# Root scaling of the first seven node groups moved to ScalarE, weights applied by one VectorE operation per group

### Which function is being tuned?

```python
messages = (x[src] + edge_msg) * edge_weight[:, None]
agg = jax.ops.segment_sum(messages, dst, num_segments=n)
combined = (1.0 + gin_eps) * x + agg
h = jax.nn.relu(combined @ W1n + b1n) @ W2n + b2n
out = h + x
out = out * jax.lax.rsqrt(jnp.mean(out * out, axis=-1, keepdims=True) + RMS_EPS) * rms_w
# and outside: x = x + out
```

### What does the change do?

The groups 0 to 6 are finished in three pieces instead of one. VectorE takes the reciprocal of group `s-4` as before. ScalarE multiplies the four blocks of this group by the reciprocals, in place, at the end of its step. VectorE multiplies the whole group (128x512) by the weights, broadcast over the four blocks, one step later, between the combine and the reciprocal. Groups 7 to 12 are finished as before.

```diff
+            SHARED = 7
...
+                def scale_out(e):
+                    act.wait_ge(inverse, e + 1)
+                    for g in range(G):
+                        out = row(e * G + g)
+                        ins = nc.scalar.activation(out, out, ACT.Copy, scale=norm[:, 2, e % 4, g:g + 1])
+                    ins.then_inc(out_scaled, 1)
+
                 for s in range(GROUPS + 4):
                     if live(s - 3):
                         square(s - 3)
...
                     if live(s - 3):
                         root(s - 3)
+                    if 0 <= s - 4 < SHARED:
+                        scale_out(s - 4)
...
-                def finish(e):
+                def invert(e):
                     n = blocks(e)
                     v.wait_ge(rms_ready, e + 1)
                     nc.vector.reciprocal(norm[:, 2, e % 4, 0:n], norm[:, 1, e % 4, 0:n]).then_inc(inverse, 1)
+
+                def weigh_out(e):
+                    v.wait_ge(out_scaled, e + 1)
+                    nc.vector.tensor_tensor(h_of(e), h_of(e), rmsw_b[:, :].unsqueeze(1).broadcast_to((128, G, D)), ALU.mult).then_inc(normed, 1)
+
+                def finish(e):
+                    n = blocks(e)
                     v.wait_ge(inverse, e + 1)
...
                 for s in range(GROUPS + 5):
                     if live(s):
                         combine(s)
+                    if 0 <= s - 5 < SHARED:
+                        weigh_out(s - 5)
                     if live(s - 4):
+                        invert(s - 4)
+                    if live(s - 4) and s - 4 >= SHARED:
                         finish(s - 4)
                     if live(s - 3):
                         mean_square(s - 3)
```

More of the change, by code:

```diff
@@ L714, in build @@
             (h_turned, weighted, combined, hidden_ps, hidden_ready, mlp_ps, out_ready,
-             squared, ms_ready, rms_ready, inverse, normed, y_ready, stored) = split_sems(
+             squared, ms_ready, rms_ready, inverse, out_scaled, normed, y_ready, stored) = split_sems(
                 "h_turned weighted combined hidden_ps hidden_ready mlp_ps out_ready "
-                "squared_out ms_ready rms_ready inverse normed_out y_ready stored_out", st)
+                "squared_out ms_ready rms_ready inverse out_scaled normed_out y_ready stored_out", st)
             G = 4
```

### Where does the old version spend its time?

How to read it: one execution, slowest core, us unless ns; L and a number is a source line. 1 busy time by engine, 2 the same in 40 slices (tenths; PEclk the granted TensorE clock), 3 DMA queues, 4 the chain that set the end, 5 groups by cost and what they waited for, 6 DMA issues and landing times. The chain is left out here.

```text
span 1333.7 us, 35685 instructions
## 1 busy us (share of the span) xinstructions
PE 1066.1 (80%) x12783; PEld 821.8 (62%) x12783; DVE 913.6 (69%) x4058; ACT 644.2 (48%) x1755; POOL 759.5 (57%) x754
## 2 busy tenths in 40 slices
PE   0546888888888888888888888888888888888886
PEld 0525666666666666666666666666666666666663
DVE  7956676676667667676766676676667667666658
ACT  7754444444444444444444445444444444444525
POOL 1153665656666666665666666556656565555445
PEclk9997999999999999999999999899999999999988
DMA  5063334333433433333343333333333433332174
GB/s 193 36 224 101 112 115 121 104 107 115 121 115 112 122 102 111 114 120 114 106 130 99 113 115 121 98 112 114 119 115 114 121 100 106 113 117 77 31 269 159
DMA packets 57741, 156.99 MB, mean 118 GB/s; under 512 B 16051, under 2 KB 23398, under 8 KB 57184
## 3 DMA queue, kind: packets, MB, share of 16 engines
q1 hardware_dynamic: 33776, 104.43, 23.6%
q0 software_dynamic: 22784, 47.07, 13.3%
q10 hardware_dynamic: 1008, 3.21, 0.7%
HBM read 147.95 MB, written 6.70 MB: 116 GB/s over the span
## 5 line engine op out<-in xcount | busy, mean ns | idle before, releaser
L1110 POOL DMA_INDIRECT arena<-node_rows,idx x712 | 715.0, 1004 | 473.1 <-ACT arena L1283 161.6
L1283 ACT ACTIVATE arena<-bank 128x294 f16<-128x294 f32 x900 | 328.7, 422 | 510.6 <-remote 273.3
L1351 DVE SCALAR_TENSOR_TENSOR arena<-iota_h,hi_f,bank 128x49 f32<-128x49 f32 x900 | 184.8, 261 | 367.9 <-PE bank L1151 268.8
L1186 PE MATMUL bank<-arena 128*128 128x294 f16 x900 | 217.4, 313 | 113.0 <-ACT arena L1283 56.2
L1273 ACT ACTIVATE arena<-bank 128x512 f32<-128x512 f32 x405 | 223.0, 601 | 123.0 <-remote 60.8
L1196 PE MATMUL bank<-t_words,arena 128*128 128x256 f16 x2205 | 276.9, 272 | 0.4 <-DVE arena L1401 0.4
L1338 DVE TENSOR_SCALAR arena<-iota_c,code 128x294 f16<-128x294 f16 x900 | 273.5, 358 | 2.1 <-PE bank L1186 2.1
L1136 PE MATMUL bank<-w1e,arena 64*128 64x128 f32 x3240 | 228.9, 274 | 7.7 <-issue 7.7
L1136 PEld LDWEIGHTS bank<-w1e,arena 64*128 64x128 f32 x3240 | 221.7, 190 | 12.6 <-issue 7.8
L1186 PEld LDWEIGHTS bank<-arena 128*128 128x128 f16 x900 | 106.0, 143 | 193.7 <-issue 127.9
L1196 PEld LDWEIGHTS bank<-t_words,arena 128*128 128x128 f16 x2205 | 199.4, 97 | 21.8 <-issue 0.8
(11 more groups left out here) (220 smaller groups left out, 838.4 us busy)
## 6 DMA issues: line engine op xcount, KB each, us to landing
arena<-in_attr SPq DMA_DIRECT2D x90, 512.0 KB
arena<-low_src SPq DMA_DIRECT2D x47, 652.5 KB, 10.1
arena<-node_rows,idx POOLq DMA_INDIRECT x712
arena<-in_attr SPq DMA_DIRECT2D x45, 128.0 KB
node_rows<-arena SPq DMA_DIRECT2D x1, 3160.5 KB, 9.0
arena<-in_x ACTq DMA_DIRECT2D x7, 448.0 KB, 10.8
arena<-in_x SPq DMA_DIRECT2D x6, 512.0 KB, 12.0
out<-arena SPq DMA_DIRECT2D x12, 224.0 KB
```

The lines of the kernel that those rows point to most:

```text
L1110: nc.gpsimd.indirect_dma_start(out=edge_rows[:, u, j, 0:ROW], out_offset=None, in_=table, in_offset=bass.IndirectOffsetOnAxis(ap=idx[:, c, ...
L1186: nc.tensor.matmul(pair_bank[:, j * 512:j * 512 + CW], low_oh[:, low_set(c, p), :, 2 * p % LB + j], code_oh[:, (c * NA + p) % PB, j, :, 0: ...
L1283: nc.scalar.activation(strip[:, u, :, tile * W:tile * W + W], pair_bank[:, j * 512:j * 512 + CW].rearrange("p (k w) -> p k w", w=W), ACT.C ...
L1351: ins = nc.vector.scalar_tensor_tensor(out=loop.picked[:, at:at + NBLK], in0=iota_h[:, :], scalar=hi_f[:, column(c), at_slot], in1=look_ps ...
```

### How fast was the old version?

| | |
|---|---|
| median of 3 runs | 1334.0 us (1332.92 to 1335.09) |
| the profiled execution | 1335.4 us, span 1333.7 us |
| VectorE busy, whole span | 913.6 us (69%) |
| ScalarE busy, whole span | 644.2 us (48%) |
| GpSimd busy, whole span | 759.5 us (57%) |
| node part: products by root and weights (L840, VectorE) | 49 operations, 20.8 us |
| node part: add of the input (L879, GpSimd, 128x512) | 12 operations, 14.2 us |
| node part, one ScalarE step (from 1315.67 us) | squares until 1316.85, relu 0.67, root 0.21 from 1317.66 |
| node part, VectorE combines (L830) start at | 1295.17, 1299.03, 1302.77, 1306.50, 1310.24, 1312.97, 1315.55, 1318.14, 1320.73 us |

### What happened to the run time?

About level: a run takes 0.14% more time than it did.

| | before | after |
|---|---|---|
| median (23 runs of each, side by side) | 1335.37 us | 1337.02 us |
| ratio after/before | | 1.0014, 95% interval 1.0008 to 1.0020 |
| profiled execution, time and span | 1335.4 and 1333.7 us | 1337.55 and 1335.8 us |
| VectorE / ScalarE / GpSimd busy, whole span | 913.6 / 644.2 / 759.5 us | 911.7 / 651.1 / 755.0 us |

By the medians the change costs 1.65 us; the ratio, which is estimated from all runs and is not the quotient of the medians, says 0.14%, about 1.9 us. From 1295 to 1324 us VectorE is busy for 24.47 us after the change and was for 28.64 us before (held operations count as busy), and the kernel is still slower, so the loss is in waits.

What follows compares the result with a forecast made beforehand. VectorE was taken to bound the node part. Step 4 gains 0.6 us and steps 5 to 7 0.33 each (1.6 together), steps 8 to 10 lose 1.8, step 11 1.5: net +1.7, 1335.7 us, range 1332.8 to 1337.6.

Steps and rivals of the forecast that it cites:

- its side: Whole kernel: chance 0.28 of slower, 0.60 of within 0.2%, 0.12 of faster by over 0.2%; net forecast +1.7 us.
- Contention between VectorE and GpSimd: Node part: VectorE operations with two SBUF operands wait for GpSimd's operation; the mean of squares would wait for the 1.18 us add.
- two stretched rows: Before the change: four products 2.28 us instead of 1.14, mean of squares 1.17 instead of 0.15, while GpSimd multiplied.
- The length of the ring: Steps 8 to 10: product, add, mean of squares, residual and combine give 3.2 us per step, losing about 0.6 each.
- Its four copies: ScalarE's added work per step: four copies, some 0.85 us, sized by the squares' 0.2 us pitch.
- ScalarE's step: ScalarE's work per step with the copies: 1.2 + 0.6 + 0.2 + 0.85 = 2.9 us, no longer less than VectorE's 2.6.
- The way through VectorE: After the add and mean of squares, residual 0.6 and combine 0.66 close a 3.2 us step.
- Step 4, the first without products: Step 4 gains 0.6 us, under the 3.4 us ring that includes GpSimd's multiplication.
- Steps 5 to 7, with GpSimd's multiplications: Steps 5 to 7, while GpSimd also multiplies, gain 0.33 us each.
- The forecast's own ring for them: While GpSimd also multiplies: 0.6 + 0.1 + 1.18 + 1.52 = 3.4 us per step.
- Step 11, which weighs the last shared group: Step 11, with group 6's late product and group 7's old finish, loses 1.5 us.
- The forecast's rival without any hold: Mean of squares and product escape GpSimd; ScalarE's 2.9 us sets steps 5 to 10, time 1332.4 us; no separate chance given.

### Why was the prediction right on the time and its side, and where its terms were off?

The prediction was 1335.7 us, 1.7 us over the 1334.0 us it started from, most likely within 0.2%, and slower rather than faster. Measured are 1337.02 against 1335.37 us: +1.65 us, ratio 1.0014 (1.0008 to 1.0020). The time lies 1.3 us above the forecast, near the upper end of its range (1332.8 to 1337.6), mostly because the kernel before, with 23 runs instead of 3, came out at 1335.37 us and not at 1334.0.

**The main cause of the slowdown** is a ring that the change closes in steps 8 to 10 (a step runs from one combine of VectorE to the next), which grew from 2.73, 2.58 and 2.59 us to 3.48 each, 2.55 us in all: weights product on VectorE (0.84 us to the start of the add), GpSimd's add (1.18), the mean of squares, held on VectorE until the add ends, the root and the four new copies on ScalarE (1.4), next product. Two edits open the ring without touching a semaphore. With the mean of squares written to PSUM its row fell from 0.87 to 0.17 us under a running add, and the kernel came from 1.0014 to 0.9998 (0.9988 to 1.0007) of the kernel before; the same edit in the kernel before gave 0.9996 (0.9986 to 1.0006), so it is the hold that it removed; a quicker handoff to the root could be no more than 0.07 us per step by the rows. With three quarters of GpSimd's add left out (one run), steps 8 to 10 fell from 3.48 to 3.0 us, ScalarE's own round.

Without the hold the change is level with the kernel before and no better, as ScalarE's round is then 3.0 us where a step took 2.6, and step 11 keeps its loss (4.67 us against 2.59). The copies stand in the ring only because the root comes before them in ScalarE's order; their reciprocals were ready 1.4 us before they began, and ScalarE stood idle for 0.36 us before the root. No run put the copies ahead of the root, so what that order would give is open.

**Contention between VectorE and GpSimd: right, and the centre of the matter.** The prediction read from two stretched rows that some VectorE operations wait for GpSimd, and that with the add moved to just behind the product, the mean of squares would be the one to wait. Both held. The Trainium skill ("SBUF — State Buffer", section "Who interferes with whom") says that VectorE and GpSimd share a pair of SBUF ports under an exclusive lock, that tensor_scalar in its two-port mode contends for it, as do VectorE instructions with two SBUF inputs against a GpSimd instruction that reads SBUF, and that the one issued first has it for the whole instruction. The traces agree: the 128x4 tensor_scalar took up to 1.32 us from SBUF to SBUF and 0.17 us with its output in PSUM, and a multiplication of GpSimd that started within 0.03 us of a product grew from 1.52 to 2.08 us. Which of two was first, the rows cannot say at such distances.

**The length of the ring: mis-sized.** The prediction gave steps 8 to 10 a length of 3.2 us and 1.8 us of loss; it was 3.48 and 2.55. It had closed the ring through VectorE, by residual and combine (1.26 us). That way was sized rightly, but the ring closes through ScalarE: the product starts 0.93 us behind the combine, where 0.66 us would do, because it waits for the copies. Its four copies were sized at 0.85 us from the 0.2 us pitch of the squares without their accumulator reads; the row says 1.26 us for four, 0.29 each in sequence. ScalarE's step, forecast at 2.9 us, is 3.0. The Trainium skill ("ScalarE: Activation LUTs", section "What ACT_TABLE_LOAD costs") states 186 ns + 0.833 ns per element for an activation with immediate scale and bias, 93 ns more for each per-partition pointer operand, and 93 ns of overlap between two in a row, which by an estimate from that page gives 293 ns for these copies; the trace agrees. The copies' scale is such an operand.

The way through VectorE is not the next limit by itself, since it needs the hold too: with three of the four copies left out, the steps 9 and 10 fell to 2.29 and 2.10 us (VectorE catching up with TensorE's 2.70 us round), as the mean of squares was then issued 0.13 and 0.05 us before the add instead of 0.33 us behind it. So the copies act by their length and by delaying the squares into the add.

**Step 4, the first without products: the gain was larger, 1.71 us against 0.6.** The prediction let GpSimd's multiplication bind there too. In the trace after, GpSimd stood idle for 0.83 us at that moment, waiting for a transfer, and the mean of squares ran at once. What sets the gain is an engine that the prediction left out, TensorE: its round is 2.70 us, and steps 3 and 4 together take two of them, 5.41 us, in all five traces with the new way, against 6.98 us before. Read so, the gain is 1.57 us, and it was the same wherever the transfer landed (1.74 to 2.64 us behind the start of step 4).

**Steps 5 to 7, with GpSimd's multiplications: 0.59 us gained against 1.0**, since the ring of 3.48 us binds there as well and step 5 took 3.67. The forecast's own ring for them, product, add and multiplication (3.4 us), was sized rightly: with the hold of the mean removed it sets two steps, at 3.29 and 3.35 us.

**Step 11, which weighs the last shared group and finishes the next in the old way: 1.87 us lost against 1.5.** The product adds 0.6 us and waits 0.26 us for the copies, and the four old products, issued 0.03 us before the add, took 2.13 us instead of 1.14. With the new way for three groups only this double step fell beside GpSimd's multiplications and took 6.82 us instead of 3.74, and the kernel came to 1.0005 (0.9994 to 1.0016).

The errors had opposite signs. In the profiled executions the terms came to -1.71 - 0.59 + 2.55 + 1.87 = +2.12 us against a forecast of -0.6 - 1.0 + 1.8 + 1.5 = +1.7; the near hit on the total is partly luck. The forecast's rival without any hold (1332.4 us) had a slip: at 2.9 us a step, steps 8 to 10 lose 0.8 us, which its sum leaves out, so that it comes to 1333.2 us by its own figures.

### What carries over to other kernels?

An operation moved off VectorE shortens a step no further than the round of the engine that takes it (here ScalarE, 3.0 us where a step took 2.6) or of a third one (TensorE, 2.70 us), and a move also changes when the other engines issue: look for which VectorE operations with operands in SBUF alone will now fall inside a GpSimd operation (here the tensor_scalar and the products were held, the reciprocal and the operations that read PSUM were not). A tiny operation that shows five times its usual duration in a row is a wait in disguise, and the chain of waits counts it as work. Where a small intermediate allows it, placing it in PSUM frees it from that wait, and a switch between two pipelinings costs a double step, which belongs where GpSimd is quiet.

### What did the runs show of the hardware that was not expected?

- With a quarter of the add left, the mean of squares issued at 1303.25 took 0.17 us although one GpSimd operation ended and the next began at about 1303.3, and neither of these was stretched (0.41 and 1.52 us).
- The reciprocal of 128x4 from SBUF to SBUF was not held: in the timeline of the kernel before (row below) it took 0.16 us amid five multiplications that kept GpSimd busy from 1290.12 to 1297.76 us, while the tensor_scalar of the same size at 1293.48 took 1.17 us.

```profile
1295.83 0.16 DVE L836 RECIPROCAL norm<-norm 128x4 f32<-128x4 f32 x1
```

- Four ScalarE copies of 128x128 with a per-partition scale took 1.26 us, 0.29 us each in sequence, where squares of the same size have a pitch of 0.2 us before their accumulator read.
